# Scores and turned scores of an attention as 32-row matmuls, one head each, four at a time

### Which function is being tuned?

```python
def attention(x):                      # x: 32 x 256 x 128, after a layer norm
    q, k, v = split(x @ W + b)         # 16 heads of 8
    scores = einsum('bqhd,bkhd->bhqk', q, k) / sqrt(8)
    scores = where(causal, scores, FILL)
    p = softmax(scores, axis=keys)
    return einsum('bhqk,bkhd->bqhd', p, v) @ out_W + out_b
x = x + attention(layernorm(x))
x = x + experts(layernorm(x))          # top 2 of 8
```

### What does the change do?

One tile `stack` replaces `q_stack` and `kz`. Head c*4+g has its queries and keys in rows 32c to 32c+24 of group g, without zeros; two further rows hold the maxima against ones. Each score matmul takes 24 of these rows, each turned one 26, and the matmuls of one step lie on the four different 32-row parts of the array: two parts take scores into two banks, the other two take turned scores of an older batch into two more. The causal masks are added behind the scores. A step covers two units, so there are six steps in the 12 slots. The exponential covers both banks of turned scores (1,024 columns, 6 a batch), the selection covers 512 or 1,024 columns, and the sums with the values come in three bursts. The negated maxima, turned and copied to `m_rows`, go to their rows of `stack` by four DMAs a batch, where ScalarE wrote them before. The row maxima stay 12 reductions of 512 columns a batch, over two pieces where there were three. Other work is moved to other slots.

```diff
+            def send_stack(b, c, part):
+                dst = stack[rows_of_slot(c, HD * part, HD), b.ring, :, :, :]
+                src = halves[32 * c:32 * c + 32, b.ring, (slice(0, 3, 2), slice(1, 3), slice(0, 4, 3))[part], :]
+                sp.dma_start(dst.bitcast(F32), src.bitcast(F32)).then_inc(stacks_in[b.ring][c // 2], 16)
+            def send_maxima(b, c):
+                sp.dma_start(stack[rows_of_slot(c, HD * PARTS, 2), b.ring, :, 0, :].bitcast(F32), m_rows[32 * c:32 * c + 2 * GROUPS, :].bitcast(F32)).then_inc(S["m_in"], 16)
...
+                    b = at(2 + layer)
+                    if b.exists:
+                        after(sp, S["m_rep"], b, 1, 1, base)
+                        sp.sem_inc(sp_passed)
+                        for c in range(SLOTS):
+                            send_maxima(b, c)
                     b = at(layer)
                     at_ring = at(RING + layer)
                     if b.exists:
                         after(sp, S["qk_hi_ok"], b, 1, 1, base)
+                        sp.sem_inc(sp_passed)
+                        if b.least == 0 and layer == 0:
+                            sp.wait_ge(ones_ok, 1)
+                        for half in range(2):
+                            after(sp, S["st_ps"], at_ring, PAIRS, PAIRS - 1 + half, base)
+                            sp.sem_inc(sp_passed)
+                            if half == 0:
                                 after(sp, S["qk_lo_ok"], b, 1, 1, base)
+                                sp.sem_inc(sp_passed)
+                            for part in range(PARTS):
+                                for c in (2 * half, 2 * half + 1):
+                                    send_stack(b, c, part)
...
+                def select_pair(b, q):
+                    kind = q // 2
+                    after(pool, S["p_exp"], b, PAIRS, q + 1, base)
                     pool.sem_inc(pool_passed)
+                    if kind < 2:
+                        view, heads = probs[:, q % 2, 2 * kind:2 * kind + 2, :, 0:P].rearrange("p g c t -> p (g c) t"), 4
+                    else:
+                        view, heads = probs[:, q % 2, :, :, SEQ:SEQ + P].rearrange("p g c t -> p (g c) t"), 8
                     nc.gpsimd.affine_select(out=view, in_=view, compare_op=ALU.is_ge, fill=0.0, base=0,
+                                            pattern=[[0, heads], [1, P]], channel_multiplier=-1).then_inc(S["p_sel"], 1)
...
+                    if slot % 2 == 0 and b3.exists:
+                        q = slot // 2
+                        kind = q // 2
+                        after(act, S["st_ps"], b3, PAIRS, q + 1, base)
+                        after(act, S["pv_ok"], b4, BURSTS, kind + 1, base)
+                        if kind < 2:
+                            dst = probs[:, q % 2, 2 * kind:2 * kind + 2, :, 0:SEQ].rearrange("p g c q -> p c g q")
+                        else:
+                            dst = probs[:, q % 2, :, :, SEQ:3 * P].rearrange("p g c q -> p c g q")
+                        nc.scalar.activation(dst, ps[:, BT[0]:BT[0] + 2, :].rearrange("p c (g q) -> p c g q", q=SEQ if kind < 2 else P), ACT.Exp, scale=SCALE)\
+                          .then_inc(S["p_exp"], 1)
...
+                    if slot == 7 and b2.exists:
+                        after(act, S["mt_ps"], b2, 1, 1, base)
+                        after(act, S["m_in"], b3, 16 * SLOTS, 16 * SLOTS, base)
+                        nc.scalar.activation(m_rows[:, :], ps[:, BA, 0:SEQ], ACT.Copy).then_inc(S["m_rep"], 1)
...
+                def score(b, p, k, i):
+                    kind, c = p // 2, 2 * (p % 2) + k
+                    g, n, qt = (i, P, 0) if kind == 0 else (2 * (kind - 1) + i, SEQ, 1)
+                    rows = rows_of_slot(c, 0, HD * PARTS)
+                    nc.tensor.matmul(ps[:, BS[(2 * p + k) % 3], i * n:(i + 1) * n], stack[rows, b.ring, g, 0, qt * P:(qt + 1) * P], stack[rows, b.ring, g, 1, 0:n],
+                                     start=(i == 0), stop=False, skip_group_check=True)
+                def turned(b, q, k, i):
+                    kind, c = q // 2, 2 * (q % 2) + k
+                    g, kt = (2 * kind + i, 0) if kind < 2 else (i, 1)
+                    n = SEQ - kt * P
+                    rows = rows_of_slot(c, 0, HD * PARTS + 2)
+                    return nc.tensor.matmul(ps[:, BT[k], i * n:(i + 1) * n], stack[rows, b.ring, g, 1, kt * P:(kt + 1) * P], stack[rows, b.ring, g, 0, kt * P:],
+                                            start=True, stop=True, skip_group_check=True)
+                def causal(b, p, k):
+                    bank = ps[:, BS[(2 * p + k) % 3], :]
+                    n = GROUPS if p < 2 else 2
+                    out = bank.rearrange("p (c k) -> p c k", c=n)[:, :, 512 // n - P:]
+                    nc.tensor.matmul(out, ident_b[:, :], mask_b[:, :].unsqueeze(1).broadcast_to([P, n, P]),
+                                     start=False, stop=True, skip_group_check=True).then_inc(S["s_ps"], 1)
+                def weigh(b, g, kt):
+                    col = 0 if g < 3 else SEQ
+                    for c in range(SLOTS):
+                        lo = g * P + c * VC if g < 3 else 3 * VG + c * VC
+                        ins = nc.tensor.matmul(ps[32 * c:32 * c + 32, BO, col + kt * P:col + SEQ], v_pad[:, b.ring, kt, lo:lo + 32],
+                                               probs[:, c // 2, g, c % 2, 0:SEQ] if kt == 0 else probs[:, c // 2, g, c % 2, SEQ:3 * P],
+                                               start=(kt == 0 and g == 0), stop=(kt == 1), skip_group_check=True)
+                    return ins
...
-                    b, u = (b1, slot - 6) if slot >= 6 else (b2, slot + 6)
-                    if b.exists:
-                        g, kind = u // 3, u % 3
-                        qt, kt = (0, 1, 1)[kind], (0, 0, 1)[kind]
-                        if u == 0:
-                            if b.least == 0 and layer == 0:
-                                pe.wait_ge(kz_ok, 2)
-                            stacks_done(pe, b, layer)
-                        if u >= 3:
-                            after(pe, S["s_max"], b, UNITS, u - 2, base)
-                        else:
-                            after(pe, S["s_max"], at(2), UNITS, UNITS - 2 + u, base)
-                        bank = ps[:, BS[u % 3], :]
-                        if kind != 1:
-                            if u == 0 and b.least == 0 and layer == 0:
+                    if slot % 2 == 0:
+                        q = slot // 2
+                        b, p = (b1, q - 3) if q >= 3 else (b2, q + 3)
+                        if b.exists:
+                            if p < 2:
+                                stacks_done(pe, b, layer, p)
+                            if p:
+                                after(pe, S["s_max"], b, UNITS, 2 * p - 1, base)
+                            else:
+                                after(pe, S["s_max"], at(2), UNITS, UNITS - 1, base)
+                        if b3.exists:
+                            if q == 0:
+                                after(pe, S["m_in"], b3, 16 * SLOTS, 16 * SLOTS, base)
+                                after(pe, S["p_exp"], b4, PAIRS, PAIRS, base)
+                            else:
+                                after(pe, S["p_exp"], b3, PAIRS, q, base)
+                        for i in range(GROUPS):
+                            for k in range(2):
+                                if b.exists and i < (GROUPS if p < 2 else 2):
+                                    score(b, p, k, i)
+                                if b3.exists and i < (GROUPS if q >= 4 else 2):
+                                    ins = turned(b3, q, k, i)
+                        if b3.exists:
+                            ins.then_inc(S["st_ps"], 1)
+                        if b.exists:
+                            if p == 0 and b.least == 0 and layer == 0:
                                 pe.wait_ge(causal_ok, 1)
-                            nc.tensor.matmul(bank.rearrange("p (c k) -> p c k", c=SLOTS), ident_b[:, :], mask_b[:, :].unsqueeze(1).broadcast_to([P, SLOTS, P]),
-                                             start=True, stop=False, skip_group_check=True)
-                        nc.tensor.matmul(bank, q_stack[0:96, b.ring, g, qt * P:(qt + 1) * P], kz[0:96, b.ring, g * SLOTS:(g + 1) * SLOTS, kt * P:(kt + 1) * P],
-                                         start=(kind == 1), stop=True, skip_group_check=True).then_inc(S["s_ps"], 1)
-                    if slot == 8 and b2.exists:
-                        after(pe, S["m_ok"], b2, 1, 1, base)
+                            for k in range(2):
+                                causal(b, p, k)
...
+                    if slot == 1 and b4.exists:
+                        after(pe, S["p_sel"], b4, PAIRS, PAIRS, base)
+                        for g in range(GROUPS):
+                            ins = weigh(b4, g, 1)
                         ins.then_inc(S["pv_ok"], 1)
...
```

(115 more changed lines are left out.)

316 lines of the change are left out of this document (83 added, 233 removed).

### What does the profiler show before the change?

The page is one execution under the profiler, slowest core; times in us unless marked ns, Lnnn a source line. Parts: engine busy times, 40 slices in busy tenths (PEclk is TensorE's granted clock), DMA queues, the critical chain, the costliest instruction groups (busy, mean ns, idle before and its releaser), DMA issues.

```text
span 1671.7 us, 48495 instructions
## 1 busy us (share of the span) xinstructions
PE 1476.5 (88%) x13238; PEld 1226.0 (73%) x13239; DVE 1213.5 (73%) x3717; ACT 1061.2 (63%) x2437; POOL 1143.1 (68%) x1649
## 2 busy tenths in 40 slices
PE   1999999999999839999469999999999975999970
PEld 1688888888888638888347777777777754999970
DVE  5788888888888645555268888888888865555544
ACT  3577777778787716666337777777877763544530
POOL 4347777777777747777535788888888774666660
PEclk9999999999999959999779999999999986999995
DMA  6112222221212033333222232232222213332219
GB/s 186 57 45 68 65 63 68 60 68 58 70 57 70 21 104 93 97 93 96 79 76 71 77 89 85 78 88 79 81 84 79 77 48 94 90 88 84 82 45 298
DMA packets 150456, 138.37 MB, mean 83 GB/s; under 512 B 23566, under 2 KB 139164, under 8 KB 150368
## 3 DMA queue, kind: packets, MB, share of 16 engines
q1 hardware_dynamic: 131808, 102.36, 22.3%
q0 software_dynamic: 17408, 33.87, 6.2%
q10 hardware_dynamic: 1152, 1.07, 0.2%
HBM read 46.58 MB, written 42.37 MB: 53 GB/s over the span
## 4 chain that ended last, share of the span: by engine, by line
PE 64%; issue 11%; POOL 8%; DVE 5%; DMA 4%; SPq 3%; ACT 3%; POOLq 0%; DVEq 0%; ACTq 0%
PE ps L835 11%; PE ps L849 10%; PE ps L810 9%; PE ps L971 7%; PE ps L808 6%; POOL back_dram L597 4%; PE ps L987 4%; PE ps L899 2%; SPq L396 2%; PE ps L979 2%; DVE neg_max L1118 2%; PE ps L883 2%; PE ps L860 2%; PE ps L871 2%; PE ps L930 2%
## 5 line engine op out<-in xcount | busy, mean ns | idle before, releaser
L637 ACT ACTIVATE probs<-ps 128x512 f32<-128x512 f32 x768 | 454.7, 605 | 139.1 <-PE ps L835 128.3
L1118 DVE TENSOR_REDUCE neg_max<-ps 128x4 f32<-128x512 f32 x768 | 504.7, 681 | 22.0 <-PE ps L810 17.8
L554 POOL TENSOR_SCALAR_AFFINE_SELECT probs<-probs 128x512 f32<-128x512 f32 x512 | 319.4, 639 | 150.6 <-ACT probs L637 144.2
L810 PE MATMUL ps<-kz,q_stack 96*128 96x512 f32 x768 | 421.9, 553 | 0.0
L597 POOL DMA_INDIRECT back_dram<-probs x288 | 282.8, 982 | 160.7 <-issue 118.8
L835 PEld LDWEIGHTS ps<-q_stack,kz 128*128 128x128 f32 x2048 | 332.3, 191 | 55.0 <-ACT probs L637 11.6
L835 PE MATMUL ps<-q_stack,kz 128*128 128x256 f32 (+1 forms) x2048 | 357.8, 277 | 3.0 <-ACT probs L637 1.6
L546 POOL DMA_INDIRECT rows_dram<-x_row,row_at x256 | 262.0, 1023 | 51.0 <-issue 46.6
L849 PE MATMUL ps<-probs,v_pad 128*32 128x256 f32 (+1 forms) x4096 | 219.5, 332 | 3.1 <-POOL probs L554 3.1
L808 PE MATMUL ps<-mask_b,ident_b 128*128 128x512 bf16 x512 | 201.3, 393 | 12.0 <-DMA kz<-halves 6.7
L987 PE MATMUL ps<-w_down,probs 128*128 x1152 | 159.3, 281 | 6.4 <-ACT probs L727 4.8
(11 more groups left out here) (177 smaller groups left out, 3084.0 us busy)
## 6 DMA issues: line engine op xcount, KB each, us to landing
kz<-halves SPq DMA_DIRECT2D x768, 32.0 KB
q_stack<-halves SPq DMA_DIRECT2D x192, 128.0 KB
probs<-rows_dram SPq DMA_DIRECT2D x144, 130.0 KB, 2.1
y_back<-back_dram SPq DMA_DIRECT2D x64, 128.0 KB
probs<-back_dram SPq DMA_DIRECT2D x16, 512.0 KB, 7.0
back_dram<-probs POOLq DMA_INDIRECT x288
rows_dram<-x_row,row_at POOLq DMA_INDIRECT x256
out<-X SPq DMA_DIRECT2D x8, 512.0 KB, 6.0
```

The costliest lines, as they stand in the source:

```text
L554: nc.gpsimd.affine_select(out=view, in_=view, compare_op=ALU.is_ge, fill=0.0, base=0, pattern=[[0, SLOTS], [1, P]], channel_multiplier=-1) ...
L637: nc.scalar.activation(dst, ps[:, BT[u % 2], :].rearrange("p (c q) -> p c q", q=SEQ if kind < 2 else P), ACT.Exp, scale=SCALE)\
L810: nc.tensor.matmul(bank, q_stack[0:96, b.ring, g, qt * P:(qt + 1) * P], kz[0:96, b.ring, g * SLOTS:(g + 1) * SLOTS, kt * P:(kt + 1) * P], ...
L1118: nc.vector.tensor_reduce(neg_max[:, b.ring, (0, 1, 1)[kind], (0, 0, 1)[kind], g * SLOTS:(g + 1) * SLOTS], ps[:, BS[u % 3], :].rearrange(" ...
```

### What were the times without the change?

| what | before |
|---|---|
| median of 3 runs | 1676.33 us (1674.37 to 1677.52) |
| the profiled execution: time, span | 1673.81 us, 1671.7 us |
| busy: PE, DVE, ACT, POOL | 1476.5, 1213.5, 1061.2, 1143.1 us |
| chain that ended last: PE, issue, POOL, DVE | 64%, 11%, 8%, 5% |
| row maxima (L1118), DVE | 768 of 681 ns |
| exponentials (L637), ACT | 768 of 605 ns |
| causal selection (L554), POOL | 512 of 639 ns |
| score matmuls (L810) in 30 to 560 and 840 to 1320 us | 384 and 362 |

### Did it help?

The kernel now needs 17.7% more time.

The kernel takes 1973.5 us (median of 4, 1963.6 to 1977.2) where it took 1676.7: 1.177 times the time, 95% interval 1.174 to 1.179. The profiled execution has a span of 1973.3 us.

The account below looks back on a forecast made before the run. VectorE was to become the bound at 13.8 and 13.4 us a batch, saving 170 us over 64 batches; 0.8 us a batch of waits left about 120 us saved from 1676.7: 1555 us, range 1490 to 1690.

Parts of the forecast that it names:

- TensorE comes down to 12 to 12.5 us a batch: Attention stages: 16 multiply rounds 2.0 us, masks about 1.5, narrow/full changes perhaps 1, in place of 8.9 us a batch.
- VectorE becomes the bound at 13.8 and 13.4 us: Attention stages: VectorE's work hardly changes and sets the batch; at that floor 64 batches would save 170 us.
- 0.8 us a batch for waits: Attention batch: allowance for stricter order of turned scores, exponential, selection, sums, and the maxima's DMA; about 120 us saved remain.
- The maxima pass through a DMA: Attention batch: the maxima's transfer, named as one reason for the 0.8 us of waits, without its own size.
- The way it could end slower: weight loads that do not overlap between row parts: Score and turned multiplies: 128-column loads, masks and changes about 10 us against 8.9, about 1750 us; chance of slower 0.21.

### Why was the prediction wrong?

**The main cause of the 297 us is that the attention's batch is no longer set by TensorE's work but by closed chains through the program order of the engines, and the longest is the loop of the stack transfers.** Projection, halves, twelve sends issued one by one, 15.4 us from the first issue until the last has landed, scores, and the next projection behind those scores: 21 us from send to send in the chain of waits, for a measured batch of 20.4 and 20.7 us, where it was 16.5 and 15.95. With only a third of the sends (those of the high halves) and every matmul, exponential and reduction at its size, the kernel took 1814.4 us and not 1973.5: 159 of the 297 us are gone. With all work and all sends kept, but the projection put ahead of the scores that wait for the stacks and the low halves ahead of that step's maxima, it took 1922.8 us, 51 less, and transfers and their issue fell from 45% of the chain to 7%.

In the rest, 138 us in the one kernel and 246 in the other, the chains of waits show two things: a second closed chain only a little shorter, from the maxima through the next sequence's norms, exponentials, steps and halves back to the maxima, and TensorE's work at a lower clock, which lies partly on that chain. No run divides the two. That the second chain counts is shown: doing GpSimd's 1.04 us power twice lengthened a batch by 1.5 to 2.0 us in the kernel with a third of the sends, and by 0.25 us in the changed kernel, where the transfer loop hides it.

Point by point:

- *TensorE comes down to 12 to 12.5 us a batch.* Right in mechanism, wrong in size. Four matmuls on four row parts do run together, at 0.22 us a round and not the 0.12 assumed, and scores, masks and turned scores went from 9.1 to 5.8 us, where 4.5 were forecast. But the granted clock fell to 0.87 and 0.76, which the forecast left out, and the untouched matmuls went from 7.3 to 10.4 us: 16.1 us of work a batch, against 16.5 before. Waits alone do not account for the clock: with scores and turned scores taken apart, on a third of the sends, TensorE was busy 593.72 of 600 us of layer 1 and its clock was 0.73. That kernel, with two matmuls at a time and not four, took 1951.9 us, 137 more.
- *VectorE becomes the bound at 13.8 and 13.4 us.* It never did: it was busy 455 of 625 us. The prediction looked for the next full engine, and in the changed kernel there is none.
- *0.8 us a batch for waits.* **This step failed.** It named the stricter order of exponentials and the maxima's transfer, and left out the twelve stack sends: the old bytes, in a loop that now closes within one pass and in which the last send lands some 5 us later. The forecast batch was VectorE's 13.8 us and these 0.8; the measured one was 20.4 in layer 0. Above the forecast 12 to 12.5 us of TensorE's work it has some 8 us. Idle time is 4.2 of them; the rest is matmuls that took longer than forecast.
- *The maxima pass through a DMA.* These are four sends of 2.6 us in all; SyncE then still waits for the halves of the next batch, so they are not on the chain.
- *The way it could end slower: weight loads that do not overlap between row parts.* That is not what happened: four start within 0.01 us. The kernel did end slower, with 0.21 given to that side, but for a cause that was not on the list.

Still open: how much of the 297 us the lower clock costs by itself (no run held it up; in one round of the second chain with a third of the sends, 19.1 us, it is at most 3.1 us by estimate, which would bring the round to some 16), whether the clock fell for the pauses or for the 24-row matmuls, why packets slow from 46 to some 160 ns from the third send on (2 KB packets are not the reason: without them the batch stayed at 20.7 us), and which part of the new order made the second chain longer than 16 us. On a third of the sends, moving the normalisation behind an exponential took 10 us away, which one execution of each does not make sure, and a second exponential of 512 columns ahead of each of the six added 52 us.

### What carries over to other kernels?

Where one engine is busy throughout, its page says nothing of how close the next bound is, and that bound need not be an engine: follow each result around until it comes back to its own start in the next pass, add up waits, issue and landing, and compare the sum with the time a pass is to take. Do not price an engine's untouched work at its old clock either, once the engine is no longer full: here it went from 7.3 to 10.4 us a batch. When work is moved to other slots, count how many slots each transfer has between the write of its source and its first reader, before and after, and whether the next pass's source is written behind that reader. A link made longer on purpose, here a 1 us power done twice, tells in one run whether a chain has slack.

### What did the runs show of the hardware that was not expected?

- Issuing a transfer costs SyncE 0.6 to 0.7 us whether it carries 32, 64 or 128 KB. In this loop the issue of twelve (8.9 us) was not the limit all the same: from the third send on one completed only every 1.1 us, and the last had landed 15.4 us after the first issue.
- Sends that write 8 rows, 64 KB each at 0.74 us distance, go from 46 ns a 1 KB packet to a median of 160 from the third send on, and the last of twelve landed 7.1 us after its issue began; eight in a row of 32 KB each, 0.72 us apart, stayed at 46 ns.
- A lengthened link can cost more than its length: 1.04 us on the chain gave 1.5 to 2.0 us a batch, with the clock of that stage down from 0.88 to 0.80. The Trainium skill, "TensorE: Matmul & The Clock Gate", What's actually happening, says that the clock depends on how busy the engine has been; layer 0 agrees before and after, 1.00 where TensorE hardly waited and 0.87 where it waits in every batch. With scores and turned scores taken apart it does not, by the busy time that the profile counts: TensorE was busy 593.72 of 600 us and its clock was 0.73.
